# 144 products of the identity with itself, put between the steps of a decoder layer's last turns

**Profiler page.** The page is one execution under the profiler, slowest core; times in us unless marked ns, Lnnn a source line. Parts: engine busy times, 40 slices in busy tenths (PEclk is TensorE's granted clock), DMA queues, the critical chain, the costliest instruction groups (busy, mean ns, idle before and its releaser), DMA issues.

```text
span 1140.7 us, 29045 instructions
## 1 busy us (share of the span) xinstructions
PE 1002.5 (88%) x8336; PEld 850.6 (75%) x8337; DVE 863.8 (76%) x2288; ACT 586.3 (51%) x1416; POOL 352.8 (31%) x317
## 2 busy tenths in 40 slices
PE   5589999999999999999999999997529999999993
PEld 4478777877777777777778777786417888888882
DVE  5666878778787887877878778785776777777771
ACT  3234546455464654646446464464804555555551
POOL 2021241432314333243332433313111444444442
PEclk8688999999999999999999999998858999999997
DMA  6100101101011010110101101016432444444442
GB/s 199 65 34 1 43 20 41 60 19 41 19 41 60 19 41 19 41 60 19 41 19 41 58 20 41 19 34 258 149 130 46 75 72 73 74 74 74 74 70 28
DMA packets 45678, 66.02 MB, mean 58 GB/s; under 512 B 7104, under 2 KB 37840, under 8 KB 45264
## 3 DMA queue, kind: packets, MB, share of 16 engines
q1 hardware_dynamic: 31632, 47.13, 12.8%
q0 software_dynamic: 13440, 17.97, 9.5%
q10 hardware_dynamic: 576, 0.53, 0.1%
HBM read 42.13 MB, written 23.48 MB: 58 GB/s over the span
## 4 chain that ended last, share of the span: by engine, by line
PE 61%; DVE 22%; issue 8%; ACT 3%; DMA 3%; POOL 2%; DVEq 1%; SPq 0%; POOLq 0%; ACTq 0%
PE psum L535 54%; DVE xn L971 3%; PE psum L898 3%; DVE R L1019 3%; DVE pT L1089 2%; DVE stats L962 2%; DMA out<-yo,yi 2%; PE psum L879 2%; PE psum L552 2%; POOL rstd L1733 1%; DVE rot_a L995 1%; DVE xc L1126 1%; DVE xb L1043 1%; DVE oh L1165 1%; DVE gate L1025 1%
## 5 line engine op out<-in xcount | busy, mean ns | idle before, releaser
L1806 POOL DMA_INDIRECT out<-yo,yi x72 | 111.5, 1549 | 176.0 <-DVE yi L1418 87.1
L1536 ACT ACTIVATE pr<-psum,nmx 128x256 f32<-128x256 f32 x256 | 117.8, 486 | 49.6 <-DVE nmx L1077 49.6
L535 PE MATMUL psum<-w,xT 128*128 x432 | 121.1, 416 | 0.7 <-issue 0.6
L1766 POOL DMA_INDIRECT slot_in<-xn,posu x64 | 67.9, 1061 | 171.7 <-DVE posu L1195 157.1
L535 PE MATMUL psum<-w,hT 128*128 x864 | 120.1, 288 | 0.3 <-DVE ysum L1412 0.2
L535 PEld LDWEIGHTS psum<-w,hT 128*128 128x128 f32 x864 | 106.8, 189 | 1.1 <-issue 0.9
L535 PEld LDWEIGHTS psum<-w,xT 128*128 128x128 f32 x432 | 77.8, 192 | 17.7 <-issue 2.8
L1743 POOL TENSOR_TENSOR ctx_l<-ctx_raw,ctx_h 128x1024 fp32r<-128x1024 f32 x16 | 38.0, 2375 | 160.7 <-ACT ctx_h L1522 160.7
L1077 DVE TENSOR_REDUCE nmx<-psum 128x2 f32<-128x512 f32 x128 | 79.5, 685 | 8.6 <-PE psum L535 7.3
L1019 DVE TENSOR_TENSOR R<-psum,DM 128x384 f32<-128x384 f32 x128 | 64.0, 552 | 23.7 <-PE psum L535 23.7
L1731 POOL TENSOR_SCALAR veps<-mv 128x2 f32<-128x2 f32 x48 | 10.5, 218 | 212.5 <-DVE mv L966 204.4
(11 more groups left out here) (205 smaller groups left out, 2617.9 us busy)
## 6 DMA issues: line engine op xcount, KB each, us to landing
xt<-slot_in SPq DMA_DIRECT2D x72, 130.0 KB
ctx_raw<-in_ctxT SPq DMA_DIRECT2D x16, 512.0 KB, 3.3
w<-in_ew SPq DMA_DIRECT2D x16, 512.0 KB, 7.0
xa<-in_x SPq DMA_DIRECT2D x16, 256.0 KB, 3.8
out<-xc SPq DMA_DIRECT2D x16, 256.0 KB, 2.2
mrow<-in_maskrow SPq DMA_DIRECT2D x16, 128.0 KB, 3.7
bias<-in_eb SPq DMA_DIRECT2D x1, 2048.0 KB, 7.1
out<-yo,yi POOLq DMA_INDIRECT x72
```

The lines of the kernel that those rows point to most:

```text
L535: return nc.tensor.matmul(o, l, r, start=first, stop=last)
L1536: ins = A.activation(pr[:, h, :], xbank(n)[:, g * T:(g + 1) * T], ACT.Exp, bias=nmx[:, t, h:h + 1], accum_out=rsum[:, t, h:h + 1])
L1766: G.indirect_dma_start(slot_in[:, :], bass.IndirectOffsetOnAxis(ap=posu[:, t, k:k + 1], axis=0), xn3[:, t, :], None).then_inc(scattered, 16)
L1806: G.indirect_dma_start(out[:, :], bass.IndirectOffsetOnAxis(ap=yi[:, k:k + 1], axis=0), yo[:, k, :], None, compute_op=ALU.add).then_inc(ad ...
```

**Timings so far.**

- median of three runs: 1139.1 us (1135.9 to 1140.89)
- the profiled execution: 1142.49 us, span 1140.7 us
- TensorE busy (matmul): 1002.5 us, 88% of the span
- TensorE's weight loads, beside the matmuls: 850.6 us, 75%
- VectorE busy: 863.8 us, 76%
- ScalarE busy: 586.3 us, 51%
- GpSimd busy: 352.8 us, 31%
- mean granted TensorE clock: 0.952 of full speed

**Reference program.**

```python
x = x + retention(layernorm(x), w_qkv, w_gated, w_proj, decay)          # 8 heads
x = x + cross_attention(ctx, layernorm(x), mask, W_src, W_tgt, W_out)    # 8 heads
t = layernorm(x)
logits = silu(t @ rw1 + rb1) @ rw2 + rb2
w = softmax(top2(logits))
eh = silu(einsum('td,edh->teh', t, ew1) + eb1)
eo = einsum('teh,ehd->ted', eh, ew2) + eb2
x = x + t + einsum('te,ted->td', w, eo)
```

**Change tried.** A function `keep_clock(n)` issues n products of the identity with itself, 128x128, into a corner of a PSUM bank that nobody reads any more. In turn B (`last`) 47 of them stand between the steps, behind a wait for the last read of retention's PSUM banks; in turn B+1 (`end`) 42, and 55 after the first phase. No other engine's program is changed.

```diff
+            def keep_clock(n):
+
+                for _ in range(n):
+                    mm(rbank(0)[:, 0:P], ident[:], ident[:], True, True)
+
             def turn(i, r, x, z):
 
                 j, k = i - 1, i - 2
+                last = x and not r
+                end = not r and not x
+                if last: pe.wait_ge(*r_read(B - 1, R_RB + 1))
+                if end: keep_clock(20)
                 if r: r_xt(i)
                 if x: x_y(j)
                 if z: z_t3(k)
                 if r: r_qk(i)
                 if r: r_g(i, 0, 0)
                 if r: r_g(i, 0, 1)
+                if last: keep_clock(7)
                 if x: x_t2(j)
                 if r: r_v(i, 0, 0)
                 if r: r_v(i, 0, 1)
                 if x: x_q(j)
                 if x: x_v(j, 1)
                 if r: r_qkt(i)
+                if last: keep_clock(5)
                 if x: x_scores(j, 0)
+                if last: keep_clock(3)
                 if r: r_v(i, 1, 0)
                 if r: r_v(i, 1, 1)
+                if end: keep_clock(3)
                 if z: z_r1(k, 0)
                 if z: z_r1(k, 1)
                 if r: r_scores(i, R_TRIOS[0])
                 if x: x_probs(j, 0, 0)
+                if last: keep_clock(2)
                 if x: x_probs(j, 0, 1)
+                if last: keep_clock(2)
                 if r: r_scores(i, R_TRIOS[1])
                 if x: x_probs(j, 0, 2)
+                if last: keep_clock(2)
                 if x: x_probs(j, 0, 3)
                 if r: r_scores(i, R_TRIOS[2])
+                if last: keep_clock(5)
                 if x: x_scores(j, 1)
+                if last: keep_clock(6)
                 if r: x_k(i)
                 if r: r_out(i, 0)
+                if end: keep_clock(10)
                 if z: z_lg(k)
                 if r: r_g(i, 1, 0)
                 if r: r_g(i, 1, 1)
                 if x: x_probs(j, 1, 0)
+                if last: keep_clock(2)
                 if x: x_probs(j, 1, 1)
+                if last: keep_clock(2)
                 if r: r_out(i, 1)
                 if x: x_probs(j, 1, 2)
+                if last: keep_clock(2)
                 if x: x_probs(j, 1, 3)
+                if end: keep_clock(9)
                 if z: z_rank(k)
                 if r: r_var(i)
                 if x: x_u(j)
                 if x: x_rb(j)
                 if r: x_v(i, 0)
                 elif x: pe.drain().then_inc(x_filled, 1)
+                if last: keep_clock(9)
                 if x: x_out(j, 0)
                 if r: r_rb(i)
                 if x: x_out(j, 1)
...
             turn(B, False, True, True)
             turn(B + 1, False, False, True)
             pe.drain().then_inc(phase1, 1)
+            keep_clock(55)
```

**Predicted.** Behind a steady loop with TensorE nearly always busy at 2.4 GHz, a chain of single steps makes TensorE wait and slow down. Savings of 0.45, 1.46, 0.94, 0.45 and 1.88 make 5.2 us; 3 taken gives 1136.0 us, range 1130.5 to 1141.0.

**Effect.** Change in run time: -0.39%.

| | before | after |
|---|---|---|
| median of 20 runs each, us | 1137.55 | 1133.03 |
| lowest and highest, us | 1134.77, 1141.68 | 1130.33, 1137.92 |
| ratio, 95% interval | | 0.9961 [0.9951, 0.9971] |
| the profiled execution, us | 1142.49 | 1132.0 |
| its span, us; mean granted clock | 1140.7; 0.952 | 1130.2; 0.978 |

The gain by the interval is 3.3 to 5.6 us. Nor does all of it come from the change: the transposes ahead of the first added product start at 783.63 us before and at 780.37 after, so 3.3 of the 10.5 us lie in front of any product. So the traces show where steps got shorter, but the sum must come from the medians.

A forecast was written before the change was run, and what follows sets the result against it.

The forecast's parts named there:

- That the products keep TensorE's clock up in the waits: Last full and closing turns: transposes, queries, logits and router's first layer run at the high clock, saving 5.2 us in all.
- That a product takes 0.165 us: Each added 128x128 product, priced by four transposes in 0.66 us; 0.28 us at the lower clock.
- the 2 to 3 behind which the forecast thought the clock might still fall: Waits in both turns: products fill only part, 2 to 3 us of idling stay each time, the clock may still fall.
- That up to 5.2 us could come back: Last full turn: 0.45 transposes, 1.46 queries, 0.94 logits; closing turn: 0.45 and 1.88; 3 of 5.2 us taken.
- That VectorE absorbs some: VectorE splits weights in between and takes back part of the saving; no size of its own.
- That the last 55 give nothing for the first tiles: First expert tile: the 55 take about 9 of 14.84 us, nearly 6 us of idling follow, so nothing counted.
- The way to a slower end, products at the low clock on the path: Products at 0.28 us: twelve between probability transposes add 3.4 us, last 55 overrun by 0.6; 1143 us; slower has 0.07.

**Why the prediction was right, and where its sum came out by luck.**

The main cause: the 89 products in the last two turns. With them alone the kernel took 0.9967 [0.9954, 0.998] of the time before (3.8 us less), with the last 55 alone 1.0000 [0.9989, 1.0011]; the whole change gave 0.9961 [0.9951, 0.9971], 4.5 us by the medians. The forecast was 3 us less, to 1136.0 us; 1133.03 was measured, inside the range.

In the two traces nearest to their medians, of the kernels with the 55 alone and with the 89 alone, the two turns took 61.41 and 58.29 us, and all the rest agrees within 0.5 us.

The luck is in the sum. Of the 3.0 us between forecast and time, half is the start, a median of three runs of 1139.1 us where that of 20 is 1137.55, and half the gain, 4.5 instead of 3 us. That 3 of a possible 5.2 us would come was a judgement without a term for each loss, and what was known of it missed both ways: a product was priced too low, and so the idling left too high, while what VectorE takes back had no price.

- **That the products keep TensorE's clock up in the waits, and that work behind the waits then takes its short time: right.** In the last full turn the transposes took 0.66 us instead of 1.11, the queries 1.70 instead of 2.93, the router's logits 1.06 instead of 1.88; in the closing turn the router's first layer 1.97 instead of 3.75. In another execution with the same 89 products the queries took 2.53 us, so the clock isn't held each time. With the last 55 products alone, which leave the turns untouched, the transposes again took 1.11 and the queries 2.93 us. The Trainium skill ("TensorE: Matmul & The Clock Gate", Part 1) says that the slower clock is the default and that activity lifts it; the traces agree, at 0.50 in the wait ahead of the tiles before, and 1.00 from 840 to 855 us with the products in it.
- **That a product takes 0.165 us: too small.** It was taken from a transposition. A product of f32 is two matmuls and two weight loads, and takes 0.236 us (110 matmuls in 13.00 us). So the seven products fill 1.7 us, not 1.2, and the twenty 4.6 of the 6 us, not 3.3. The idling that stays is 1.5 to 1.7 us, and not the 2 to 3 behind which the forecast thought the clock might still fall. That is probably why the gain came out above 3 us; no run with more or fewer products shows it.
- **That up to 5.2 us could come back: about right in kind, but not all of it reaches the end.** By spans of the timeline the transposes in the last turn give their whole 0.46 us. From the queries to the scores it is 4.19 instead of 5.29 us. The logits' 0.82 us are eaten: from there to the weighted sum of the values 6.67 instead of 6.77 us, with the products between the probabilities' transposes partly at the low clock. In the trace with increments in place of the last 55 these ran at the high clock, and it took 5.95 us.
- **That VectorE absorbs some: right, and it is the largest loss.** The router's first layer in the closing turn became 1.78 us shorter, but the logits behind it came only 0.57 us sooner (5.57 instead of 6.14 us). The chain of waits of the changed kernel shows who is in the way:

```profile
823.87 5.67 DVE w L1227 x5
829.54 0.61 DVE r L1167
```

  VectorE splits five blocks of expert weights ahead of the router's activation, in either kernel. Before, it was done with them and waited 0.94 us for ScalarE; now the activation waits for it.
- **That the last 55 give nothing for the first tiles: right in the time, wrong in the reason.** The reason given was that nearly 6 us of idling follow them. It was 1.42 us, since the products are longer, and in the profile of the changed kernel the first hidden layer did run in 1.65 us. Even so the 55 alone moved the time by 0.0 ± 1.2 us. In that run, as in the other one that had the 55 without the 89, the clock fell again in the first hidden layer (2.40 and 2.84 us). Nor did the third tile start sooner: its transposition began 19.95 us after the router's ranks with the 55 alone, where it waited for the rows, and 19.94 with the 89 alone, where the first tiles ran at the low clock. From the ranks to the first output layer it took 24.72 and 24.74 us. On top of the 89 the 55 may be worth up to about a microsecond (23.91 against 24.74 us there in one trace each; 0.8 us between the medians); the intervals don't separate that from nothing.
- **The way to a slower end, products at the low clock on the path: it happened in part.** Between the last probabilities' transposes two pairs of products took 1.06 us instead of 0.61, and the nine ahead of the ranks 3.26 us, so that from the logits to the ranks it was 3.96 us instead of 3.32. Those 0.6 us are a real loss, but far from the 3.4 us that this way was priced at.

A rival that the two profiles suggest fell: with the products the program is longer, and a 16 KB load of instructions no longer meets the third tile's rows, which landed in 4.02 us before. With 64 semaphore increments on TensorE's queue and no product they landed in 2.05 us, but the kernel took 0.9996 [0.9979, 1.0014]. What stays open is a layout effect of the 89 products' own 356 instructions: the runs that kept the program's length with semaphore increments were longer by the increments themselves (about 0.16 us each), so their times can't show it. Their steps show that the length alone doesn't keep the clock up: the transposes took 1.09 and the queries 2.93 us. The turns, 3.1 us shorter in the two typical traces, account for most of the 3.5 us between the medians of these two kernels. In the two profiled executions of before and after the turns differ by 1.9 us only.

**What to carry to other kernels.**

Where TensorE waits between short steps of a chain, small products on a constant in the waits can hold its clock, and what they give is the shorter steps behind the waits, less what another engine's queue holds back. Size them by a product of the same kind and type, not by a transposition. That the wait's end should stay free is advice that no run here tried. Measure each place alone: here 89 of 144 products gave all that can be measured, and the longest run of 55, with the best-looking trace, nothing that can be told from zero. And a product that runs at the low clock in a short wait is itself a delay, as the nine ahead of the ranks were.

Don't explain a median by two profiles: of the 10.5 us between them 3.3 lay ahead of the first added product, and 2 in a transfer that was late in one execution. Compare several traces cut at the same instructions, and the place of each profiled execution among its runs.

**What was not expected of the hardware.**

- The clock also fell while TensorE was at work without a break. In the timeline of the changed kernel, behind the wait of 1.63 us ahead of the logits, the same four transposes take 0.63 us first and 1.06 us later (the granted clock is 1.00 from 802.9 to 804.7 us and 0.50 from 804.9 to 808):

```profile
803.79 0.63 PE L708 MATMUL psum<-ident,pr 128*128 128x128 f32 x4
...
806.27 1.06 PE L708 MATMUL psum<-ident,pr 128*128 128x128 f32 x4
```

- Where the clock falls differs between executions of kernels whose turns have no products: the weighted sum of the values took 1.97 us before and 3.58 with the last 55 alone, and the turns 59.66 and 61.41 us (63.21 in a third, of which 2 are a late transfer). The Trainium skill ("TensorE: Matmul & The Clock Gate", Part 1) says that the number of slow matmuls ahead of the rise varies from run to run; the traces agree in that the place isn't fixed.

```profile
814.31 1.97 PE L535 MATMUL psum<-pT,v 128*32 128x256 f32 x32 [0.65 <-DVE pT L1089]
```

```profile
811.28 3.58 PE L535 MATMUL psum<-pT,v 128*32 128x256 f32 x32 [0.65 <-DVE pT L1098]
```

- A semaphore increment on TensorE's queue takes about 0.16 us (220 of them in an idle stretch of 34.68 us), some two thirds of a 128x128 product of f32 (0.236 us), and doesn't hold the clock: it is no cheap filler.
- Loads of instructions count among the work of the 16 DMA engines, beside data (1 packet of 0.02 MB, 5.0% of them from 858 to 860 us of the kernel before). The Trainium skill ("Runtime: NRT & Kernel Launch", Instruction fetch mechanics) says that each engine's own queue fetches 16 KiB at a time and that this is mostly hidden. The size agrees with the packet, and moving that load with the 64 increments left the median where it was (1137.9 and 1137.91 us); that it delayed the third tile's rows in the one profiled execution isn't shown.
